# Output rows filled with a bias by four DMAs, twelve tiles scattered with an accumulating DMA

**Profile.** One profiled execution on the slowest core, in us unless ns is written; L12 is line 12 of the kernel. 1 busy time (PEld: TensorE's weight loads), 2 busy tenths in 40 slices (PEclk: granted clock), 3 DMA queues, 4 the chain that ended last, 5 costly groups with the idle time before them and its releaser, 6 DMA issues.

```text
span 167.9 us, 2990 instructions
## 1 busy us (share of the span) xinstructions
PE 148.5 (88%) x793; PEld 77.0 (46%) x802; DVE 130.0 (77%) x328; ACT 101.0 (60%) x173; POOL 110.4 (66%) x138
## 2 busy tenths in 40 slices
PE   6798593999889999999999999998999999999900
PEld 2396272465435555444344344343444444465400
DVE  4738779669568587899999999998688688699930
ACT  7927579376679399697687697563424424423200
POOL 5353475683534754458978979879769669675650
PEclk9959999699999999999999999999999999999985
DMA  4827968833620202243962846746532532511031
GB/s 168 313 71 194 330 233 268 286 103 108 172 80 0 63 4 63 63 64 76 148 155 65 187 111 80 168 111 98 129 86 39 125 89 40 125 64 62 2 141 47
DMA packets 29039, 19.86 MB, mean 118 GB/s; under 512 B 24288, under 2 KB 24288, under 8 KB 29024
## 3 DMA queue, kind: packets, MB, share of 16 engines
q1 hardware_dynamic: 26320, 11.28, 28.5%
q0 software_dynamic: 2560, 8.39, 15.8%
q10 hardware_dynamic: 144, 0.01, 0.0%
HBM read 9.71 MB, written 4.19 MB: 83 GB/s over the span
## 4 chain that ended last, share of the span: by engine, by line
PE 35%; DVE 17%; ACT 8%; issue 7%; DMA 7%; POOL 5%; DVEq 1%; ACTq 0%; POOLq 0%
DMA a_t<-a_nat 7%; PE ps_ya L702 6%; PE ps_ya L704 5%; PE ps_ya L703 5%; PE ps_h L678 4%; PE ps_h L680 4%; PE ps_h L679 4%; PE ps_ya L745 3%; DVE amax L1073 2%; POOL ffn_round L392 2%; POOL out_dram L381 2%; ACT unread L461 1%; DVE xg L1048 1%; DVE ffn_max L1136 1%; DVE a_nat L1100 1%
## 5 line engine op out<-in xcount | busy, mean ns | idle before, releaser
L678 PE MATMUL ps_h<-wt,x_t 128*128 (+1 forms) x76 | 29.6, 389 | 1.5 <-DVE x_t L963 1.5
L358 POOL TENSOR_TENSOR ctx_sb<-xg,bias_row 128x512 f32<-128x512 f32 x16 | 20.3, 1267 | 15.6 <-DVE xg L1048 15.6
L679 PE MATMUL ps_h<-wt,x_t 128*128 (+1 forms) x76 | 29.5, 388 | 0.0
L680 PE MATMUL ps_h<-wt,x_t 128*128 (+1 forms) x76 | 29.4, 387 | 0.0
L702 PE MATMUL ps_ya<-wt,a_t 128*128 (+1 forms) x72 | 27.4, 380 | 1.8 <-DMA a_t<-a_nat 0.9
L703 PE MATMUL ps_ya<-wt,a_t 128*128 (+1 forms) x72 | 27.3, 379 | 0.0
L704 PE MATMUL ps_ya<-wt,a_t 128*128 (+1 forms) x72 | 27.3, 379 | 0.0
L381 POOL DMA_INDIRECT out_dram<-ctx_sb,row_of x16 | 17.3, 1081 | 5.8 <-DVE ctx_sb L1132 3.1
L323 POOL DMA_INDIRECT xg<-in_x_dram,row_of x16 | 16.0, 997 | 6.2 <-issue 3.8
L329 POOL TENSOR_TENSOR rs<-ve,half 128x1 f32<-128x1 f32 x16 | 11.7, 729 | 10.9 <-DVE ve L938 7.0
L1048 DVE SCALAR_TENSOR_TENSOR xg<-ps_ya,y_coef,xg 128x512 f32 (+1 forms) x18 | 13.5, 750 | 6.5 <-PE ps_ya L704 4.9
(11 more groups left out here) (177 smaller groups left out, 310.8 us busy)
## 6 DMA issues: line engine op xcount, KB each, us to landing
ctx_sb<-in_ctx_dram SPq DMA_DIRECT2D x3, 1024.0 KB, 8.3
ctx_sb<-in_ctx_dram SPq DMA_DIRECT2D x2, 512.0 KB, 3.9
ffn_sb<-in_L_ffn_weight_dram SPq DMA_DIRECT2D x1, 1024.0 KB, 6.1
xg<-in_x_dram,row_of POOLq DMA_INDIRECT x16, 3.6
bias_in<-in_L_ffn_bias_dram SPq DMA_DIRECT2D x1, 256.0 KB, 7.5
out_dram<-ctx_sb,row_of POOLq DMA_INDIRECT x16, 3.0
a_t<-a_nat SPq DMA_TRANSPOSE x12, 3.5
x_t<-x_nat SPq DMA_TRANSPOSE x10, 2.8
```

What stands on the lines that cost most here:

```text
L358: gp.tensor_tensor(x1b[i % 3], xg[:, i, :], bias_row[:, :], ALU.add).then_inc(R["x1b"], 1)
L678: pe.matmul(to, x_hi, hi, start=(k == 0), stop=False)
L679: pe.matmul(to, x_lo, hi, start=False, stop=False)
L680: mm = pe.matmul(to, x_hi, lo, start=False, stop=(k == K - 1))
```

**Starting point.**

| | before |
|---|---|
| median of 3 executions | 171.9 us (170.16 to 172.51) |
| profiled execution, its own time | 170.78 us |
| its span in the profile | 167.9 us |
| PE busy | 148.5 us (88%) |
| DVE busy | 130.0 us (77%) |
| POOL busy | 110.4 us (66%) |
| ACT busy | 101.0 us (60%) |
| DMA moved | 19.86 MB |

**Task.**

```python
def _L0_xattn_ref(hidden_states, token_ids, Wg, Wu, Wd):
    ...
    expert_ids = jnp.minimum(tid // tokens_per_expert, E - 1)
    for e in range(E):
        g = jax.nn.silu(jnp.einsum('bsd,fd->bsf', hidden_states, Wg[e]))
        u = jnp.einsum('bsd,fd->bsf', hidden_states, Wu[e])
        y = jnp.einsum('bsf,df->bsd', g * u, Wd[e])
        out = jnp.where((expert_ids == e)[..., None], y, out)
    return out
def _L0_ffn_ref(x, weight, bias):
    ...
    x_scale = jnp.maximum(x_max / QMAX, 1e-12)
    x_q = jnp.clip(jnp.round(x / x_scale), QMIN, QMAX).astype(jnp.int8)
    acc = jnp.einsum('bnd,od->bno', x_q.astype(jnp.int32), w_q.astype(jnp.int32))
    y = acc.astype(jnp.float32) * x_scale.astype(jnp.float32) * w_scale[None, None, :]
    y = y + bias
    return y.astype(x.dtype)
x = x + jnp.tanh(g_xattn[0]) * _L0_xattn_ref(_layernorm(x, axis=-1), itok, ctx, ctx, ctx)
x = x + jnp.tanh(g_ffn[0]) * _L0_ffn_ref(_layernorm(x, axis=-1), weight, bias)
```

**Modification.** SP writes the bias row to all 2,048 rows of the output with four plain DMAs of 1 MB, at the tops of steps 3 to 6. The first scatter waits for all four. For tiles 0 to 11 GpSimd no longer forms x1b; it adds yt and xg, and the scatter adds its rows to those in the output (compute_op=ALU.add). Tiles 12 to 15 are formed with x1b and scattered plainly, as before.

```diff
--- before.py
+++ after.py
@@ -181,6 +181,7 @@
         ctx_in = [sem(f"ctx_in{n}") for n in range(E + 1)]
         gathered = [sem(f"gathered{t}") for t in range(T)]
         scattered = [sem(f"scattered{b}") for b in range(4)]
+        biased_out = sem("biased_out")
         x_turned = [sem(f"x_turned{b}") for b in range(4)]
         a_turned = [sem(f"a_turned{b}") for b in range(4)]
         consts = sem("consts")
@@ -217,6 +218,8 @@
 
         BY_DVE, BY_DVE_LAST = 4, T - 4
 
+        BIAS_STEPS = range(3, 7)
+
         BY_DMA = 6
 
         def normed_at(s):
@@ -272,6 +275,13 @@
             sp.dma_start(bias_in[:, :], ffn_bias.rearrange("(a d) -> a d", a=1).to_broadcast([P, D]))\
               .then_inc(ffn_in, 16)
             for s in range(J):
+                if s == BIAS_STEPS[0]:
+                    sp.wait_ge(bias_ready, 1)
+                if s in BIAS_STEPS:
+                    n = s - BIAS_STEPS[0]
+                    parts = T // len(BIAS_STEPS)
+                    sp.dma_start(out_rows.rearrange("(t p) d -> p t d", p=P)[:, n * parts:(n + 1) * parts, :],
+                                 bias_row[:, :].unsqueeze(1).to_broadcast([P, parts, D])).then_inc(biased_out, 16)
                 for t in normed_at(s - 1):
                     if t >= BY_DMA:
                         sp.wait_ge(R["xln"], t - BY_DMA + 1)
@@ -348,13 +358,8 @@
             gather(5)
 
             def biased(i):
-                if i == 0:
-                    gp.wait_ge(bias_ready, 1)
                 gp.wait_ge(R["x1"], i + E + (i == L))
-                if i - 3 < BY_DVE_LAST:
-                    after(gp, R["o"], i - 2)
-                else:
-                    gp.wait_ge(o_dve, i - 2 - BY_DVE_LAST)
+                after(gp, o_dve, i - 2 - BY_DVE_LAST)
                 gp.tensor_tensor(x1b[i % 3], xg[:, i, :], bias_row[:, :], ALU.add).then_inc(R["x1b"], 1)
 
             def rounded(i):
@@ -369,18 +374,21 @@
 
             def summed(i):
                 gp.wait_ge(R["yt"], i + 1)
-                gp.wait_ge(R["x1b"], i + 1)
                 after(gp, scattered[i % 4], 16 * (i // 4))
-                gp.tensor_tensor(o_[i % 4], yt[i % 2], x1b[i % 3], ALU.add).then_inc(R["o"], 1)
+                gp.tensor_tensor(o_[i % 4], yt[i % 2], xg[:, i, :], ALU.add).then_inc(R["o"], 1)
 
             def scatter(i):
+                rows = bass.IndirectOffsetOnAxis(ap=row_of[:, i:i + 1], axis=0)
+                if i == 0:
+                    gp.wait_ge(biased_out, 16 * len(BIAS_STEPS))
                 if i < BY_DVE_LAST:
                     gp.wait_ge(R["o"], i + 1)
+                    gp.indirect_dma_start(out_rows, rows, o_[i % 4], None, bounds_check=N - 1,
+                                          compute_op=ALU.add).then_inc(scattered[i % 4], 16)
                 else:
                     gp.wait_ge(o_dve, i - BY_DVE_LAST + 1)
-                gp.indirect_dma_start(out_rows, bass.IndirectOffsetOnAxis(ap=row_of[:, i:i + 1], axis=0),
-                                      o_[i % 4], None, bounds_check=N - 1,
-                                      oob_is_err=False).then_inc(scattered[i % 4], 16)
+                    gp.indirect_dma_start(out_rows, rows, o_[i % 4], None, bounds_check=N - 1,
+                                          oob_is_err=False).then_inc(scattered[i % 4], 16)
 
             def ffn_scaled():
                 for c in range(K):
@@ -393,7 +401,7 @@
                                      ALU.mult, ALU.add).then_inc(ffn_rounded, 1)
 
             for s in range(J):
-                if 0 <= s - 5 < T:
+                if BY_DVE_LAST <= s - 5 < T:
                     biased(s - 5)
                 if s + 2 < BY_DVE:
                     x_rstd(s + 2)
@@ -1127,7 +1135,7 @@
 
             def summed(i):
                 dve.wait_ge(R["yt"], i + 1 + (i == L))
-                dve.wait_ge(R["x1b"], i + 1)
+                dve.wait_ge(R["x1b"], i - BY_DVE_LAST + 1)
                 dve.wait_ge(scattered[i % 4], 16 * (i // 4))
                 dve.tensor_tensor(o_[i % 4], yt[i % 2], x1b[i % 3], ALU.add).then_inc(o_dve, 1)
 
```

**After the run.** Run time went up by 5.5%.

The changed kernel takes 180.94 us, the median of 4 executions (179.6 to 183.15), against 171.03 us for the kernel before beside it: 9.9 us slower. The ratio is 1.0546, with an interval of 1.0409 to 1.0683; it leaves out the changed kernel's run of 183.15 us, which counts as a slow one (2.0% above the fastest). The profiled execution took 179.6 us and its span is 177.7 us; before it was 167.9 us.

A forecast was written before the change was run, and what follows sets the result against it. The prediction took TensorE to bound the kernel where the change acts. It summed 171.9 - 0.5 + 0.5 + 0.3 to about 172.2 us, range 170.0 to 176.0.

The forecast's parts named there:

- TensorE bounds the stretch from 60 to 140 us, and only 1.84 us of idle time can be won: From 60 to 140 us TensorE is busy 78.16 of 80 us, so GpSimd's saving can win only 1.84 us.
- GpSimd's twelve additions, 15.2 us, are off the path: Twelve bias additions of 1267 ns leave GpSimd, but TensorE's waits name a DMA, not GpSimd.
- A gain of 0.5 us, as in the sum: TensorE idle time closed through earlier reciprocal roots and roundings on GpSimd, put at 0.5 us faster.
- The fills are mostly hidden; 0.5 us for a late transpose: 4 MB of writes on SP's queue, about 45 to 70 us, mostly hidden; 0.5 us for a late x_t transpose.
- The strongest case for a slower kernel: SP's 8.3 us fill ahead of a transpose, about half exposed, plus a_t delays: about 177 us; over 2% slower: 0.20.
- The accumulating scatters cost 0.3 us in all through the a_t transposes: Scatters also read their rows; if that doubles their 3.0 us landing, they meet a_t transposes on the engines: 0.3 us.
- The last four tiles keep their path, so the tail stays: At the kernel's end, the last four tiles take the same path as before, so no change there.

**Why the prediction was wrong.**

The measured cause: the accumulating form of the twelve scatters. With only that form put back to plain, and the fills and GpSimd's saving kept, the kernel took 170.86 us; with it 180.94 us. Its harm goes by the transposes of a_t, which DMAs of SP make for TensorE in twelve of the nineteen steps: they landed in 5.6 us, against 3.5 in the kernel before and 3.6 with plain scatters, and TensorE waited 10.0 us for them, against 0.9 and 2.3.

The steps of the prediction, one by one:

- *TensorE bounds the stretch from 60 to 140 us, and only 1.84 us of idle time can be won.* Right. With plain scatters the fills and the saving on GpSimd together left the time where it was: 170.86 us against 171.11.
- *GpSimd's twelve additions, 15.2 us, are off the path.* Right. Where they were kept and the accumulating scatters used, the time was 182.92 us instead of 180.94, so they are worth some 2 us at most, and that in a kernel that is already slowed. A gain of 0.5 us, as in the sum, does not stand out from the spread of the runs in any of them.
- *The fills are mostly hidden; 0.5 us for a late transpose.* Mostly hidden they are, but not by way of a transpose. A fill landed in 4.7 us, not the 8.3 us of a load, the x_t transposes kept their 2.8 us, and TensorE was busy for 19.81 of 20 us from 60 to 80 us. In the kernel before, TensorE waited 0.8 us for the part of a_t that VectorE writes, and 1.3 us in each kernel with fills, which may be their half microsecond; no run had the fills alone. The strongest case for a slower kernel was built on a fill ahead of a transpose, and that was the wrong suspect.
- *The accumulating scatters cost 0.3 us in all through the a_t transposes.* This is the step that failed. The meeting of the two transfers had been named, and its size was off by a factor of 30: the form costs 10.1 us (180.94 - 170.86). The assumption under it, that a scatter would take twice its 3.0 us to land, came true: the eleven accumulating scatters issued between 70 and 150 us have a median of 6.2 us. What it would cost TensorE was not worked out from anything: the estimate took no account of how tightly the transpose already stood behind the scatter in each of eleven steps. And it had no term at all for GpSimd's work on the descriptors, which grew from 1.06 to 1.60 us.
- *The last four tiles keep their path, so the tail stays.* Right; their scatters stayed plain, with a median of 1008 ns on GpSimd.

How the loss of 10.1 us is made up. First, GpSimd needs 1.60 us instead of 1.06 to issue an accumulating scatter, and this half microsecond turns the order round. In the kernel before, a plain scatter had run through the DMA engines (82.8% of them in the microsecond up to 99.7 us) just before the packets of the a_t transpose came. In the changed kernel the transpose's packets are there first, and those of the scatter follow only 3.2 us after its issue, instead of 1.6 us, in the middle of the transpose. Plain scatters delayed by an operation of 0.54 us took 174.93 us, so by the medians this part is 4.1 us; by the lowest runs (172.47 against 170.13 us) it is 2.3 us. Second, the transfer is longer. The share of the GpSimd queue is 16.0% of a span of 168.4 us with plain scatters and 22.5% of 177.7 us with accumulating ones: 26.9 and 40.0 us of all sixteen engines, or 1.09 us more for each of the twelve scatters, with the same 8.39 MB. It is longer without a transpose beside it too: where the scatters were issued a step later, an accumulating one took 2.05 us of all sixteen engines and a plain one 0.67. This is the account of the remaining 6 us. That this part comes from the transfer's length is what is left when the start is equal; no run lengthened a plain transfer by itself, so it is argued and not shown.

The Trainium skill, "DMA: Bandwidth & Descriptors", section "Issuing engines are not separate DMA queues", says that DMAs "will ultimately run on the same 16 DMA engines and interleave with each other", whichever engine issued them. The trace of the changed kernel agrees: from 101.1 to 103.1 us the scatter of GpSimd has 68.2% of them and the transpose of SP 34.0%.

TensorE's clock also fell for a short while. TensorE had been idle for 3.94 of 20 us from 100 to 120 us, and its granted clock was 0.91 in the mean from 120 to 140 us, where the kernel before had 1.00. In the chain of waits of the changed kernel (start, us) matmuls then take twice the time for some 3.4 us, which is the clock at 1.2 instead of 2.4 GHz:

```profile
121.88 0.22 PE ps_ya L712
122.10 0.42 PE ps_ya L710
...
125.08 0.43 PE ps_h L686
125.51 0.22 PE ps_h L687
```

That is 0.09 of 20 us, about 1.8 us of clock given away in this stretch. It does not add to the difference of the two kernels as a whole: over the span the mean granted clock was 0.968, against 0.963 in the kernel before, which had 0.91 in its first 40 us where the changed kernel had 0.96. That the idle time made the clock fall is not shown by any run.

Could the accumulating scatter be put elsewhere in the step? Issued one step later, ahead of GpSimd's sum, it left the transposes alone (3.1 us), but the kernel still took 180.11 us, as TensorE now waited 8.0 us for GpSimd's rounding, which stood behind the scatter. With plain scatters in that place it took 176.29 us, 4.4 us over the kernel before beside it, so about half of the loss there is the order and not the form. With the rounding in front of it, it took 187.52 us, as VectorE's subtraction that feeds the transpose now took 2.80 us instead of 0.68. Neither move found a place for it. Whether another order of GpSimd's and VectorE's work has one stays open.

**What to carry to other kernels.**

A cost must be priced against what it meets, not by its own size: half a microsecond more on an issuing engine and one microsecond more in the DMA engines became ten, as a transfer on the critical path stood right behind it in each of eleven steps. Before a DMA is given a slower form, look in the trace at which transfer follows it in the DMA engines and how much room there is between them. And when work is taken from an engine that no wait on the path names, put its gain at zero, so that any new cost decides the sign.

**What the runs showed of the hardware.**

- An accumulating indirect scatter of 128 rows of 2 KB took GpSimd 1.60 us against 1.06 for a plain one. It was carried by more packets: the queue had 3328 instead of 2560 with the same 8.39 MB, which is 64 more for each of the twelve. It took 1.09 us more of all sixteen engines, and 2.05 us against 0.67 where it had them to itself. The profile's page counts 9.71 MB read from HBM in both kernels, so the reading of the output rows doesn't show in that figure.
- A fill of 1 MB from a broadcast row in SBUF landed in 4.7 us; a load of 1 MB took 8.1 us in the same kernel.
- A VectorE operation with two inputs in SBUF that begins during GpSimd's descriptor work, with a GpSimd sum right behind it, waits until the sum has ended: 2.54 us for a 128x1 product that takes 0.21 to 0.58 us elsewhere, 1.92 us beside a plain scatter in the same place (whose descriptor work is 0.54 us shorter), and 2.80 us for a 128x512 subtraction that takes 0.68 us elsewhere. An operation with one input in PSUM that began with the descriptor work, at 97.92 us in the kernel with the rounding ahead of the scatter, kept its 0.75 us. The Trainium skill, "SBUF — State Buffer", section "Who interferes with whom", says that a VectorE instruction with two SBUF inputs contends with a GpSimd instruction that reads SBUF. The trace agrees for the sum. The product began at 98.25 us, while the sum's record starts only at 98.86, and beside the plain scatter at 98.20 and 98.81 us. By itself it would have been over before the sum, so the stall seems to begin with the descriptor work; no run held the two apart.
